# Turning four layer inputs by DMA instead of by TensorE, with new orders on every engine

## The edit

It has three parts. The inputs of graph 0's second layer (pieces 4 to 7 of kind "xt") join `CROSSED`. The loads at the start of the SyncE queue, which stood in a fixed sequence, become pieces with slots of their own. All slots, lags and holding times of PSUM banks are replaced.

```diff
 CROSSED["wt"] = {(b, k) for b in range(B) for k in range(LAYERS * T)}
+CROSSED["xt"] = {(0, k) for k in range(T, LAYERS * T)}
...
-put("cx", 0, 66.14, 67.99, 68.65, 69.78, 92.16, 93.04, 96.01, 99.35)
+put("cx", 0, 67.78, 68.53, 70.9, 71.47, 88.71, 92.45, 94.64, 97.49)
...
+put("hb", 0, -506.71)
+put("hm", 0, -535.16, -480.47, -476.93, -451.9)
+put("hr", 0, -580.92, -574.01)
+put("hv", 0, -571.69)
+put("hw", 0, -583.78, -576.14)
...
-put("u", 0, 58.46, 58.61, 58.62, 60.76, 76.43, 76.99, 77.27, 78.15)
+put("u", 0, 57.91, 57.91, 57.91, 59.26, 78.63, 79.01, 79.01, 79.2)
...
-put("xt", 0, 53.44, 54.66, 56.66, 56.66, 69.91, 73.49, 74.12, 74.13)
+put("xt", 0, 53.76, 54.59, 55.65, 55.86, 71.97, 71.98, 73.37, 73.37)
...
-put("cx", 1, 137.44, 138.48, 141.3, 146.09, 260.97, 347.95, 392.59, 465.03)
+put("cx", 1, 141.98, 143.21, 145.98, 147.22, 193.28, 207.88, 223.8, 259.99)
...
-    "sp": {"h1": (1.5, 1.5), "tu": (2, 4.76), "wt": (5.41, 9.77), "xt": (1.5, 1.5)},
+    "sp": {"h1": (1.5, 1.5), "tu": (2, 0.07), "wt": (-1.23, -10.47), "xt": (-1.11, 1.5)},
...
-HELD = {"cx": 2.01, "h1": 0.95, "ot": 1.43, "pr": 2.31, "pv": 1.13, "qk": 2.78, "tu": 1.05, "u": 0.46, "v": 1.85, "wt": 0.6, "xt": 1.15}
+HELD = {"cx": 0.49, "h1": 0.98, "ot": 0.65, "pr": 0.91, "pv": 0.78, "qk": 2.39, "tu": 0.83, "u": 1.06, "v": 0.22, "wt": 2.31, "xt": 0}
...
             for t in range(0, T, 2):
                 sp_q.dma_start(x_res[:, 0, t, :], by_tile(x, 0)[:, t, :]).then_inc(x_loaded[t], 16)
-            for j in (WQ, WK):
-                sp_q.dma_start(staged(j)[:, :, FIRST], weight_source(j)[:, :, FIRST]).then_inc(w_loaded[stage_of(j)], 16)
-            sp_q.dma_start(staged(WV), weight_source(WV)).then_inc(wv_loaded, 16)
-            load_mask(0, 0)
-            for j in (WQ, WK):
-                sp_q.dma_start(staged(j)[:, :, REST], weight_source(j)[:, :, REST]).then_inc(rest_loaded[j], 16)
-            sp_q.dma_start(row_t[:, BV, :], rows[:, BV, :]).then_inc(bv_loaded, 16)
-            for t in range(1, T):
-                load_mask(0, t)
+
             def step(kind, b, k):
-                if kind == "x1":
+                if kind == "hw":
+                    sp_q.dma_start(staged(k)[:, :, FIRST], weight_source(k)[:, :, FIRST]).then_inc(
+                        w_loaded[stage_of(k)], 16)
+                elif kind == "hr":
+                    sp_q.dma_start(staged(k)[:, :, REST], weight_source(k)[:, :, REST]).then_inc(rest_loaded[k], 16)
+                elif kind == "hv":
+                    sp_q.dma_start(staged(WV), weight_source(WV)).then_inc(wv_loaded, 16)
+                elif kind == "hb":
+                    sp_q.dma_start(row_t[:, BV, :], rows[:, BV, :]).then_inc(bv_loaded, 16)
+                elif kind == "hm":
+                    load_mask(0, k)
+                elif kind == "x1":
                     sp_q.dma_start(x_res[:, 1, :, :], by_tile(x, 1)).then_inc(x1_loaded, 16)
```

More of the change, by code:

```diff
@@ L105, in put @@
         SLOTS[kind, b, first + k] = round(100 * slot)
-put("ad", 0, 14.06)
-put("co", 0, -221.51)
-put("cx", 0, 66.14, 67.99, 68.65, 69.78, 92.16, 93.04, 96.01, 99.35)
[L111 to L128, removed]
-put("u", 0, 58.46, 58.61, 58.62, 60.76, 76.43, 76.99, 77.27, 78.15)
-put("v", 0, -46.27, 4.65, 5.32, 8.75)
-put("vs", 0, -130.6, -47.86, 34.77, 475.67)
@@ L132 @@
[L132 to L139, removed]
-put("xt", 0, 53.44, 54.66, 56.66, 56.66, 69.91, 73.49, 74.12, 74.13)
-put("ad", 1, 123.01)
-put("cx", 1, 137.44, 138.48, 141.3, 146.09, 260.97, 347.95, 392.59, 465.03)
@@ L143 @@
[L143 to L164, removed]
@@ L165 @@
-put("wd", 1, 138.87, 141.89, 147.97, 147.97, 219.98, 263.62, 282.11, 333.63)
-put("wt", 1, 120.69, 123.46, 125.84, 135.21, 174.97, 184.94, 187.79, 254.61)
-put("xt", 1, 105.69, 111.98, 114.5, 114.5, 144.66, 154.81, 156.82, 157.23)
-LAGS = {
[11 rows of a table removed]
+put("ad", 0, -17.29)
+put("co", 0, -67.75)
+put("cx", 0, 67.78, 68.53, 70.9, 71.47, 88.71, 92.45, 94.64, 97.49)
+put("ex", 0, 60.19, 60.19, 60.19, 64.47, 78.93, 80.02, 80.02, 80.98)
+put("fo", 0, 97.1, 100.71, 112.25, 117.95)
+put("h1", 0, -125.99, -92.51, -92.51, -88.91)
@@ new lines @@
+put("hb", 0, -506.71)
[3 more added lines that the diff above has]
+put("hw", 0, -583.78, -576.14)
+put("la", 0, -281.43, -205.57, -167.6, -145.15, 46.78, 49.67, 51.49, 53.4, 69.23, 70.09, 72.21, 73.14, 89.87,
+    95.72, 95.72, 100.94)
+put("lb", 0, -172.94, -156.16, -141.07, -121.52, 52, 52, 52, 53.41, 70.1, 70.1, 72.05, 72.05, 90.94, 96.67,
+    96.67, 112.29)
+put("mk", 0, -134.1, -87.41, -20.02, -8.32)
+put("ot", 0, 12.09, 16.71, 17.33, 19.06, 31.32, 34.69, 40.94, 40.94, 44.13, 44.15, 50.6, 50.6)
@@ new lines @@
+put("pr", 0, 55.76, 55.76, 56.33, 60.57, 61.45, 61.54, 62.07, 62.82, 64.44, 64.44, 65.45, 67.56, 76.4, 76.4,
+    77.84, 77.84, 81.46, 81.46, 81.98, 83.21, 83.21, 84.33, 85.45, 87.18)
+put("pv", 0, 9.61, 13.79, 16.91, 17.14, 28.94, 29.4, 36.41, 36.45, 43.45, 43.45, 48.87, 48.87)
+put("qk", 0, -31.08, -24.96, -24.96, -24.78, -17.39, 11.39)
+put("rw", 0, 7.5)
+put("tu", 0, 0.79, 0.79, 2.16, 4.3, 5.55, 5.55, 8.65, 8.65, 9.66, 10.49, 10.49, 14.03, 14.03, 15.17, 15.45,
+    15.45, 15.62, 18.01, 18.51, 18.57, 22.11, 24.01, 24.01, 24.95, 24.95, 28.89, 28.89, 30.36, 30.36, 30.68,
+    33.37, 33.37, 34.65, 36.84, 36.96, 36.96, 38.18, 39.07, 39.07, 40.36, 42.68, 44.01, 44.58, 44.58, 45.06,
+    46.46, 46.46, 46.46)
@@ new lines @@
+put("u", 0, 57.91, 57.91, 57.91, 59.26, 78.63, 79.01, 79.01, 79.2)
+put("v", 0, -8.08, 0.14, 0.14, 3.79)
+put("vs", 0, -61.84, -57.92, 1.17, 4.2)
+put("wd", 0, 64.44, 67.49, 67.69, 69.16, 85.17, 88.66, 91.54, 94.39)
+put("wl", 0, -251.79, -197.16, -186.34, -73.21, -52.28, -44.84, first=3)
+put("wm", 0, -102.67, -80.73)
+put("wm", 0, 11.69, 24.05, 25.61, 32.85, 36.66, 54.35, first=3)
+put("wr", 0, -66.21, -59.28)
+put("wt", 0, 60.54, 61.28, 62.09, 66.7, 79.72, 84.01, 85.4, 86.32)
+put("wv", 0, -142.92)
@@ new lines @@
+put("x1", 0, -269.89)
+put("xt", 0, 53.76, 54.59, 55.65, 55.86, 71.97, 71.98, 73.37, 73.37)
+put("ad", 1, 100.36)
+put("cx", 1, 141.98, 143.21, 145.98, 147.22, 193.28, 207.88, 223.8, 259.99)
+put("en", 1, 37.43, 107.99, 115.57, 121.66, 150.53, 179.86, 188.17, 195.07)
+put("ex", 1, 125.05, 125.05, 125.9, 132.38, 160.87, 160.87, 167.53, 177.71)
+put("fo", 1, 245.32, 261.78, 402.68, 421.32)
+put("h1", 1, 17.77, 17.77, 17.77, 17.77)
+put("la", 1, 2.65, 6.29, 13.94, 13.94, 93.24, 97.74, 110.46, 113.33, 141.53, 144.73, 145.82, 146.83, 200.93,
+    217.46, 225.21, 262.64)
@@ new lines @@
+put("lb", 1, 12.41, 12.41, 18.12, 18.26, 98.64, 108.89, 114.75, 118.83, 144.25, 146.27, 148.28, 151.47, 216.84,
+    236.39, 269.81, 315.7)
+put("mk", 1, 33.02, 44.36, 45.99, 53.44)
+put("mm", 1, 37.61, 42.88, 44.38, 49.53)
+put("ot", 1, 62.47, 62.6, 74.78, 75.81, 77.86, 77.86, 85.99, 88.1, 91.98, 93.55, 108.11, 108.11)
+put("pr", 1, 113.59, 113.59, 116.09, 116.9, 118.05, 120.19, 120.73, 130.1, 132.92, 132.99, 134.02, 137.69,
+    149.68, 151.72, 151.72, 154.18, 165.85, 168.35, 168.52, 169.21, 176.83, 178.43, 178.88, 188.05)
@@ new lines @@
+put("pv", 1, 61.4, 61.4, 70.29, 70.29, 73.35, 73.35, 83.01, 85.16, 90.67, 91.85, 98.44, 102.89)
+put("qk", 1, 20.5, 20.5, 22.48, 33.52, 40.53, 52.6)
+put("tu", 1, 48.51, 48.51, 50.91, 51.58, 52.38, 57.76, 57.76, 57.76, 57.76, 57.81, 57.81, 62.29, 63.11, 63.44,
+    65.6, 66.58, 66.58, 66.58, 66.98, 67.46, 69.59, 71.89, 71.89, 72.23, 73.85, 74.2, 74.29, 76.92, 79.09,
+    79.81, 80.1, 80.4, 80.74, 80.94, 82.23, 82.8, 85.94, 86.83, 88.33, 88.33, 88.33, 89.3, 92.4, 92.6, 95.41,
+    95.41, 95.41, 95.45)
@@ L182 @@
+put("u", 1, 123.64, 129.12, 129.43, 129.43, 157.97, 158.56, 158.56, 161.53)
+put("v", 1, 48.66, 51.96, 51.96, 51.96)
+put("vs", 1, 52.23, 52.23, 52.45, 53.02)
+put("wd", 1, 135.2, 137.23, 142.93, 143.39, 181.4, 186.64, 186.64, 205.37)
+put("wt", 1, 130.38, 132.24, 137.59, 139.33, 167.21, 168.91, 182.88, 188.05)
+put("xt", 1, 99.49, 113.79, 119.68, 120.52, 146.22, 150.41, 152.37, 152.43)
+LAGS = {
[11 rows of a table added]
 }
-HELD = {"cx": 2.01, "h1": 0.95, "ot": 1.43, "pr": 2.31, "pv": 1.13, "qk": 2.78, "tu": 1.05, "u": 0.46, "v": 1.85, "wt": 0.6, "xt": 1.15}
+HELD = {"cx": 0.49, "h1": 0.98, "ot": 0.65, "pr": 0.91, "pv": 0.78, "qk": 2.39, "tu": 0.83, "u": 1.06, "v": 0.22, "wt": 2.31, "xt": 0}
```

## What the kernel has to compute

```python
h = relu(layernorm(x));  x = x + attention(h, adj)         # 12 heads, masked by adj
h = relu(layernorm(x))
for each of 2 layers:
    u = h @ h.T / sqrt(384)
    delta = softmax(u) * adj
    attn = delta / (delta.sum(-1) + 1e-10)
    hl, hs, hr = h @ wl.T + bl, h @ ws.T + bs, h @ wr.T + br
    ctx = (attn * upper) @ hl + diag(attn) * hs + (attn * lower) @ hr
    h = relu(layernorm(ctx) * g + beta)
x = x + h
```

## Where the time went without the edit

| what | before |
|---|---|
| time, median of 3 runs | 286.97 us (284.17 to 287.03) |
| profiled execution, time / span of its slowest core | 284.39 us / 282.7 us |
| TensorE matmuls busy | 264.1 us, 93% |
| VectorE busy | 242.0 us, 86% |
| ScalarE busy | 181.0 us, 64% |
| GpSimd busy | 175.3 us, 62% |
| share of the ending chain: TensorE / VectorE / DMA | 68% / 13% / 6% |
| transposing DMAs | 40 (24 for probabilities, 16 for layer weights), median 3.2 us to landing |
| granted TensorE clock, mean over the span, all cores | 0.993 to 0.996 |

### Profiler output for the unedited kernel

One profiled execution on the slowest core, in us unless ns is written; L12 is line 12 of the kernel. 1 busy time (PEld: TensorE's weight loads), 2 busy tenths in 40 slices (PEclk: granted clock), 3 DMA queues, 4 the chain that ended last, 5 costly groups with the idle time before them and its releaser, 6 DMA issues.

```text
span 282.7 us, 7386 instructions; the slowest of 8 cores (279.9 to 282.7 us)
## 1 busy us (share of the span) xinstructions
PE 264.1 (93%) x2611; PEld 168.4 (60%) x2611; DVE 242.0 (86%) x674; ACT 181.0 (64%) x433; POOL 175.3 (62%) x218
## 2 busy tenths in 40 slices
PE   6898999999999999999999999999999979999880
PEld 2454666866786566667576675667656646566440
DVE  1858999999888996998899999989977989879776
ACT  1445999999999888496739799984533520435300
POOL 3599992950766899836933819996862353415672
PEclk9999999999999999999999999999999999999998
DMA  6892002368035430453550619464400150002343
GB/s 146 247 322 104 1 5 84 87 162 308 20 78 187 78 74 0 78 114 63 100 101 9 129 34 170 82 108 79 150 1 2 38 97 17 0 0 53 65 145 111
DMA packets 51716, 25.77 MB, mean 91 GB/s; under 512 B 43104, under 2 KB 49504, under 8 KB 51552
## 3 DMA queue, kind: packets, MB, share of 16 engines
q1 hardware_dynamic: 50528, 23.86, 35.5%
q10 hardware_dynamic: 1152, 1.45, 1.9%
HBM read 13.24 MB, written 1.57 MB: 52 GB/s over the span
## 4 chain that ended last, share of the span: by engine, by line
PE 68%; DVE 13%; DMA 6%; SPq 4%; POOL 3%; issue 3%; ACT 2%; DVEq 0%; ACTq 0%
PE ps L551 27%; PE ps L557 13%; PE ps L652 8%; PE ps L625 7%; PE ps L667 6%; PE ps L612 5%; DMA adj_mix<-in_weights 4%; DVE ln_st L865 1%; SPq L1220 1%; DVE sp L834 1%; DVE xn L890 1%; DMA wt<-nat 1%; PE ps L600 1%; SPq L1200 1%; DVE u_sb L986 1%
## 5 line engine op out<-in xcount | busy, mean ns | idle before, releaser
L551 PE MATMUL ps<-w,ht 128*128 128x384 f16 x432 | 73.8, 326 | 0.4 <-DVE v_nat L952 0.4
L696 ACT ACTIVATE sp<-sp,neg_max 128x512 f32<-128x512 f32 x96 | 68.8, 721 | 1.7 <-DVE neg_max L834 1.6
L834 DVE CUSTOM_DVE_ANT_0 sp<-ps,maskb 128x512 f32<-128x512 f32 x96 | 63.9, 685 | 6.5 <-PE ps L667 4.7
L551 PEld LDWEIGHTS ps<-w,ht 128*128 128x128 f16 x432 | 41.9, 98 | 26.9 <-issue 0.8
L1116 POOL TENSOR_TENSOR w<-hf,w 128x384 f16<-128x384 f32 x32 | 31.4, 989 | 32.5 <-ACT w L787 32.4
L557 PE MATMUL ps<-ident,sp 128*128 128x128 f32 x288 | 36.8, 275 | 0.8 <-ACT sp L696 0.8
L557 PEld LDWEIGHTS ps<-ident,sp 128*128 128x128 f32 x288 | 32.0, 141 | 7.0 <-issue 4.4
L1120 POOL TENSOR_TENSOR nat<-sp,nat 128x512 f16<-128x512 f32 x24 | 28.0, 1181 | 12.1 <-ACT nat L703 12.1
L712 ACT ACTIVATE pt<-ps 128x512 f32<-128x512 f32 x59 | 32.6, 594 | 4.6 <-PE ps L557 4.4
L652 PE MATMUL ps<-w,wt 128*128 128x384 f16 x144 | 26.2, 326 | 0.3 <-POOL wd L529 0.3
L551 PE MATMUL ps<-h_t,w 128*128 128x512 f16 (+1 forms) x135 | 24.9, 336 | 0.0
(11 more groups left out here) (100 smaller groups left out, 492.2 us busy)
## 6 DMA issues: line engine op xcount, KB each, us to landing
u_sb<-in_weights SPq DMA_DIRECT2D x4, 576.0 KB, 8.1
adj_mix<-in_adj SPq DMA_DIRECT2D x2, 1024.0 KB, 7.5
row_t<-in_rows SPq DMA_DIRECT2D x1, 1920.0 KB, 11.8
adj_mix<-in_weights SPq DMA_DIRECT2D x3, 576.0 KB, 6.8
out<-x_res SPq DMA_DIRECT2D x8, 192.0 KB, 2.0
maskb<-in_adj SPq DMA_DIRECT2D x4, 256.0 KB, 8.9
maskb<-in_adj ACTq DMA_DIRECT2D x4, 256.0 KB, 3.4
pt<-in_weights SPq DMA_DIRECT2D x2, 384.0 KB, 11.1
```

The lines of the kernel that those rows point to most:

```text
L551: last = nc.tensor.matmul(dst, left(c, a), right(c, b), start=(n == 0), stop=(n == len(terms) - 1))
L696: nc.scalar.activation(sp[:, r, :], sp[:, r, :], ACT.Exp, bias=neg_max[:, n:n + 1], scale=-1.0, accum_out=z_att[:, n:n + 1]).then_inc(expe ...
L834: nc.vector.tensor_tensor_reduce(sp[:, r, :], ps[:, SCORE_BANKS[n % G], :], maskb[:, t, :], -SCORE_SCALE, BIG, ALU.add, ALU.min, neg_max[: ...
```

## Measured

New time over old: 1.0063, so slower.

| what | before | after |
|---|---|---|
| time, median (runs side by side on one chip) | 286.33 us (20 runs) | 287.92 us (20 runs) |
| ratio after/before, with its 95% interval | | 1.0063 [1.0043, 1.0083] |
| profiled execution, time / span of its slowest core | 284.39 / 282.7 us | 288.9 / 287.2 us |
| spans of the eight cores in it | 279.9 to 282.7 us | 283.9 to 287.2 us |
| span averaged over the eight cores and the runs | 281.8 us (on other chips, beside the experiments) | 284.8 us |

The kernel is 0.6% slower, a small difference but clear of its uncertainty. Two of the 20 runs of each kernel, at over 315 us, found the chip in a slower state; the medians hold them and the ratio leaves them out.

The account below looks back on a forecast made before the run. TensorE was taken to bound the kernel where the change acts, busy for 264.09 of 282.70 us. The sum 1.3 - 0.3 + 1.5 gave 2.5 us, from 286.97 to about 284.5 us, range 280.5 to 289.5 us.

Parts of the forecast that it names:

- Twelve transposes off TensorE are worth 1.3 us, and come off the end: Graph 0's second-layer input transposes, in a stretch without idle time: removing twelve from TensorE should shorten the end by about 1.3 us.
- The DMA's latency is covered, 0.3 us lost: Transposing DMAs of those inputs land after 3.0 to 4.6 us; graph 1's attention fills nearly all, perhaps 0.3 us lost.
- The new order gains 1.5 us of the 18.6 us of idle time: Reordering reaches TensorE's other idle time, 18.6 us in all, 9.3 us of it after 260 us; gain about 1.5 us.
- The strongest way to the other side, 290 us: Inputs queue behind probability transposes, second layer starts some 3 us late, new tail loses 1 to 2 us; about 290 us.

## Looking back

### Why the prediction was wrong

The forecast was 284.5 us, 2.5 us faster than before; the measured time was 287.92 us against 286.33 us before on the same chip, a ratio of 1.0063 [1.0043, 1.0083]. The time lies within the range given (280.5 to 289.5 us) and on the other side of no change.

**The main cause of the outcome** is that in the new order graph 1's last input tile is ready some 2.7 us later (210.90 us instead of 208.18 on core 2), and that the waiting this brings to TensorE drops its clock to half. TensorE, whose next product `u` needs that tile, does two products of graph 1's first layer first. They are missing further back, where seven products used to follow `u` and five do now: there TensorE waits 3.06 us, not 1.52, for the low halves that GpSimd writes, and behind this wait the granted clock is 0.50 for 3.4 us or more on seven of eight cores, where it had been 1.00. The clock's part is shown. When twelve empty matmuls filled the wait, with nothing else changed, the clock stayed at 1.00 on all cores, the mean span of a core fell from 284.8 to 283.2 us and the ratio to the kernel before from 1.0063 to 1.0021 [0.9998, 1.0044]. The rest goes with the late tile. With the clock full, TensorE takes 92.7 us from graph 0's second context products to the last of graph 1's, where it took 90.3 before. With the two products moved back behind `u`, the long wait became waits of 0.57 and 1.80 us for VectorE's `xn`, the same stretch took 93.0 us and the kernel as long as ever (ratio 1.0055), so the lateness isn't made by where TensorE has them. What makes it stays open. In the stretch before the tile VectorE is busy 2.64 us longer, with two more score passes and two more evictions, and GpSimd 3.67 us longer; no run separated the two, and moving graph 0's last tile alone earlier didn't cure it.

**Twelve transposes off TensorE are worth 1.3 us, and come off the end.** This step held, with less at the end than where the work is done: with twelve empty transposes put back, their stretch took 1.2 us more and the mean core 0.8 us more. That the comparison of before and after doesn't show it is the new order's doing: on equal work TensorE reached graph 1's first `u` 0.2 us later than before. It wasn't idle longer up to there (5.24 us, 5.41 before); other matmuls took longer, the transposes of the attention's probabilities most of all (39.5 us busy instead of 36.8).

**The DMA's latency is covered, 0.3 us lost.** This held. The four transposes landed after 2.7 to 3.0 us (3.0 to 4.6 was forecast from the transposes of the kernel before), and no TensorE wait names one. It holds by the new order only. With the crossing alone in the old order the kernel took 299.62 us, ratio 1.0481: SyncE stood 21.8 us before three input transposes and TensorE waited 8.30 us for a probability transpose behind them.

**The new order gains 1.5 us of the 18.6 us of idle time.** This is the step that failed; it was put down as an estimate with little behind it. In its place the order lost: with some 1.2 us saved by the transposes and 1.6 us lost in all, its own share is a loss of about 2.8 us (an estimate, the difference of the two). The 9.3 us of idle time after 260 us stayed 9.3 us, with the last transpose at 3.09 us where it was 3.04. From graph 1's first `u` on, core 2 lost 3.6 us on equal work: 1.54 by the longer wait, 1.68 by the stretch behind it. Even with the clock kept there was no gain. Two things had to be asked of the new slots, all of them replaced. The first is when graph 1's last input tile gets ready. The second is how much work they leave TensorE behind the last `u`, the only cover that it has at that place. Seven products cover 10.40 us and leave a wait of 1.52 us; five cover 7.48 us and leave 3.06 us, so of the 2.92 us of cover moved away 1.54 us came back as a longer wait.

**The strongest way to the other side, 290 us.** It named two things. One was that the four inputs are delayed behind probability transposes; they weren't, as no TensorE wait on either stands in the stretch. The other, a tail that loses 1 to 2 us, is what happened, and the loss there was larger, 3.6 us on core 2.

**The clock** had no term in the sum. The traces show 1.00 (2.4 GHz) behind a wait of 1.52 us and, on seven of eight cores, 0.50 (1.2 GHz) behind one of 3.06 us. A term for it would have doubled the price of the lost cover: from `u` to its end TensorE takes 65.13 us on core 2, and 63.62 us with the wait filled, so 1.5 us come on top of the 1.5 us of wait. The Trainium skill, page "TensorE: Matmul & The Clock Gate", section "What's actually happening", has a hardware monitor that sets the clock by how busy TensorE has recently been, with 1.2 GHz as the idle level. The trace agrees: what filled the wait did no useful work and still kept the clock at 1.00.

**Why the time rose less than the spans.** The mean core lost 3.0 us, the median time 1.6 us. The metric is the slowest core. In the runs of before that one stood 1.9 to 2.7 us above the mean of the eight, not always the same core, and in those of after 1.4 us. In the profiled executions a wait of 5.1 us of core 0's ScalarE for a weight and a weight load of 12.69 us in the ending chain are gone, so the new order of the loads seems to have done this. No run isolated this part.

### What to carry to other kernels

Judge a new order by the waits that end last in the tail, and count there how much independent work is left behind the last producer: here 2.92 us of cover less came back as 1.5 us of longer wait and 1.5 us of half clock. Then ask why the work was moved: put back, it left the time as it was, since it had only filled the wait for a late input. A wait on TensorE that grows from 1.5 to 3 us has to be priced twice, once as idle time and once as half clock behind it, and a dozen empty matmuls in it is a cheap test of the second price. Work taken from a full engine is worth its time there, here 1.2 us, but an order that moves every other piece can spend more than that. And a turn moved to an in-order DMA queue needs a place in that queue behind everything that is ready sooner.

### What the runs showed of the hardware that was not expected

A wait of 3.06 us was enough to halve TensorE's clock on seven of eight cores, and the eighth, with the same wait, kept it. The same wait halved it on five cores of eight when twelve empty transposes stood far ahead of it, and on three when graph 0's last tile came earlier. Shorter waits did it too: two of 0.57 and 1.80 us with 0.52 us of work between them on four cores, and, with graph 1's layers in the order of before, one of 1.96 us on three. Core 1 had half clock for more than 6 us behind the long wait, the others for 3.4 us. In three sets of runs of before, with 1.52 us, 4 to 8% of the executions of a core have a mean clock under 0.99; after it is 89%, and none with the wait filled. When the crossing alone was put into the old order, a wait of 8.3 us and one of 3.3 us together brought 10.2 us of half clock, worth at most 5.1 us of time beside the 11.6 us of the waits.
